# Row scatters placed behind key and query features, loads moved off ScalarE, statistics four chunks ahead, six weight buffers

**Trace summary.** One profiled execution on the slowest core, in us unless ns is written; L12 is line 12 of the kernel. 1 busy time (PEld: TensorE's weight loads), 2 busy tenths in 40 slices (PEclk: granted clock), 3 DMA queues, 4 the chain that ended last, 5 costly groups with the idle time before them and its releaser, 6 DMA issues. The chain is left out here.

```text
span 227.5 us, 6689 instructions
## 1 busy us (share of the span) xinstructions
PE 198.3 (87%) x2267; PEld 159.3 (70%) x2267; DVE 130.9 (58%) x420; ACT 124.0 (55%) x293; POOL 141.7 (62%) x165
## 2 busy tenths in 40 slices
PE   0399899589999999999999999999999999999930
PEld 0256466456666666666666666999999999999930
DVE  5737735959876667665665575345544455444420
ACT  3167797345654455544555565856666666666600
POOL 1847863022267777777777711018888888888885
PEclk9999999969999999999999999999999999999995
DMA  4945999950011111111112654168999999999331
GB/s 128 286 127 150 200 132 288 303 133 1 4 38 60 55 48 43 58 61 58 54 58 69 201 128 146 48 214 166 179 205 204 211 210 200 211 205 208 58 35 9
DMA packets 32191, 29.53 MB, mean 130 GB/s; under 512 B 5504, under 2 KB 24480, under 8 KB 32160
## 3 DMA queue, kind: packets, MB, share of 16 engines
q1 hardware_dynamic: 24752, 24.14, 40.6%
q0 software_dynamic: 6640, 4.24, 13.7%
q10 hardware_dynamic: 768, 0.74, 1.1%
HBM read 20.17 MB, written 11.49 MB: 139 GB/s over the span
## 5 line engine op out<-in xcount | busy, mean ns | idle before, releaser
L397 POOL DMA_INDIRECT out<-k_all,slots_all x39 | 61.0, 1563 | 25.4 <-DVE k_all L938 18.4
L715 ACT ACTIVATE q_all<-feat,w_slot 128x128 f32<-128x128 f32 x156 | 44.6, 369 | 28.4 <-PE feat L563 17.1
L372 POOL DMA_INDIRECT sorted_x<-rows_all,place_i x32 | 31.7, 990 | 15.6 <-PE kv_bank L471 8.4
L563 PE MATMUL feat<-v_all,w_slot 128*128 128x128 f32 x312 | 41.3, 275 | 0.0
L563 PEld LDWEIGHTS feat<-v_all,w_slot 128*128 128x128 f32 x312 | 38.0, 192 | 0.1
L672 ACT ACTIVATE k_feat<-feat 128x1024 f32<-128x1024 f32 x16 | 16.4, 1025 | 28.0 <-PE feat L449 28.0
L861 DVE TENSOR_SCALAR q_feat<-feat 128x1024 f32<-128x1024 f32 x16 | 19.6, 1225 | 16.2 <-PE feat L460 16.1
L679 ACT ACTIVATE q_feat<-feat 128x1024 f32<-128x1024 f32 x16 | 16.4, 1026 | 19.0 <-PE feat L460 19.0
L328 POOL TENSOR_SCALAR rows_all<-x_all,meanvar,rstd 128x128 f32<-128x128 f32 x23 | 18.7, 822 | 11.7 <-DVE rstd L747 11.7
L854 DVE TENSOR_SCALAR k_feat<-feat 128x1024 f32<-128x1024 f32 x16 | 19.6, 1224 | 10.6 <-PE feat L449 10.6
L460 PE MATMUL feat<-q_all,rw_bd 32*128 32x256 f32 x256 | 19.0, 411 | 7.4 <-DVE k_feat L854 7.4
(11 more groups left out here) (118 smaller groups left out, 313.0 us busy)
## 6 DMA issues: line engine op xcount, KB each, us to landing
w_slot<-w1x SPq DMA_DIRECT2D x39, 258.0 KB
sorted_x<-ones_f SPq DMA_DIRECT2D x1, 2535.0 KB, 17.6
x_all<-in_x SPq DMA_DIRECT2D x8, 256.0 KB, 3.8
w1x<-in_w SPq DMA_DIRECT2D x1, 2048.0 KB, 24.2
out<-res SPq DMA_DIRECT2D x16, 128.0 KB, 1.7
slots_all<-sorted_x SPq DMA_DIRECT2D x23, 65.0 KB
out<-k_all,slots_all POOLq DMA_INDIRECT x39
slots_all<-sorted_x SPq DMA_DIRECT2D x1, 520.0 KB, 5.8
```

Of the source, the lines that this page charges most:

```text
L372: pool.indirect_dma_start(sorted_x, bass.IndirectOffsetOnAxis(ap=place_i[:, t:t + 1], axis=0), rows_all[:, t, :], None).then_inc(x_moved, 16)
L397: pool.indirect_dma_start(out_rows, bass.IndirectOffsetOnAxis(ap=slot_rows[j % SLOT_RING][:, D + 1:XW].bitcast(I32), axis=0), y_sb[j % Y_R ...
L563: ins = pe.matmul(bank[:, a * P:(a + 1) * P], w1_slot[j % W1_RING][:, a * P:(a + 1) * P], xsT[j % X_RING][:, :], start=True, stop=True)
L715: act.activation(hidden_T[j % H_RING][:, a * P:(a + 1) * P], hid_bank[j % HID][:, a * P:(a + 1) * P], ACT.Gelu, bias=w1_slot[j % W1_RING][ ...
```

**Old kernel.**

- time, median of 3 runs: 228.54 us
- profiled execution: time / span: 229.5 us / 227.5 us
- TensorE busy (matmul): 198.3 us, 87%
- GpSimd busy: 141.7 us, 62%
- VectorE busy: 130.9 us, 58%
- ScalarE busy: 124.0 us, 55%
- mean granted TensorE clock: 0.979
- 39 indirect DMAs of `put`: 61.0 us, 1563 ns each
- 32 indirect DMAs of `move`: 31.7 us, 990 ns each

**Reference program.**

```python
xn = layernorm(x)                                # (16, 256, 128)
# attention: 16 heads of 8, 64 features a head
q, k, v = heads(xn, Wq, bq), heads(xn, Wk, bk), heads(xn, Wv, bv)
qp = relu(q @ rw) + 1e-6;  kp = relu(k @ rw) + 1e-6
kv = einsum('bhsf,bhsd->bhfd', kp, v)
norm = einsum('bhsf,bhf->bhs', qp, kp.sum(axis=2))
attn = (einsum('bhsf,bhfd->bhsd', qp, kv) / (norm + 1e-6)) @ Wo + bo
# experts: top1 of 8, gate = p1 / (p1 + p2)
p = softmax(xn @ wr + br)
ffn = gate * (gelu(xn @ w1[top1] + b1[top1]) @ w2[top1] + b2[top1])
return x + attn + ffn
```

**Change tried.** The order of several instructions changes and two sizes.

- GpSimd's scatters of rows: before, they stood at the end of a step behind `kf_ps`, `qf_ps` and `kv_ps` of the batch after next, one behind each. Now two stand directly behind `kf_ps` and one behind `qf_ps` of the step.
- Six small loads move from ScalarE's list to SyncE's, behind the loads of `rw`.
- Chunk 0 is normalised by VectorE alone (`NORM[0] = 0`; the number is GpSimd's share of four tiles); its queries and keys are projected ahead of the turning of chunk 1.
- Row statistics and deviations run four chunks ahead instead of three; the table load for Exp comes after the last projection.
- TensorE does 20 transposes of the identity ahead of the first rows and 4 behind them.
- The ring of first-layer expert weights has six buffers instead of four, and all six are loaded ahead of the last stores.

```diff
@@ -35,16 +35,18 @@
 RT = 8
 AHEAD = 16
 PARTS = [(0, 2), (2, 8), (8, AHEAD)]
-MOVES = {b: 3 for b in range(3, 13)} | {13: 2}
+FIRST_MOVES = 4
+KF_MOVES = {i: 2 for i in range(FIRST_MOVES, 15)}
+QF_MOVES = {i: 1 for i in range(FIRST_MOVES, 14)}
 SLOT_RING = AHEAD
 Y_RING = 16
 R_RING = 4
-W1_RING = 4
+W1_RING = 6
 X_RING = 4
 H_RING = 4
 HID = 3
 REGS = 3
-NORM = [2] + [3] * (CHUNKS - 1)
+NORM = [0] + [3] * (CHUNKS - 1)
 WX = I + IB
 LN_EPS = 1e-5
 EPS = 1e-6
@@ -237,6 +239,9 @@
                 sp.dma_start(x_all[:, CB * c:CB * (c + 1), :],
                              x_b[CB * c:CB * (c + 1)].rearrange("b p n -> p b n")).then_inc(x_in[c], 16)
 
+            def every_row(v):
+                return bass.AP(v.tensor, v.offset, [[0, P]] + [list(d) for d in v.ap])
+
             load_x(0)
             sp.dma_start(wq_sb[:, :], Wq).then_inc(wts_in, 16)
             sp.dma_start(wk_sb[:, :], Wk).then_inc(wts_in, 16)
@@ -251,6 +256,12 @@
             sp.wait_ge(zeroed, 1)
             for h in range(H):
                 sp.dma_start(rw_bd[h * DK:(h + 1) * DK, (h % GH) * F:(h % GH + 1) * F], rw[h]).then_inc(rw_in, 16)
+            sp.dma_start(bias_v, every_row(bv)).then_inc(vro_in, 16)
+            sp.dma_start(bias_r, every_row(br)).then_inc(vro_in, 16)
+            sp.dma_start(bias_o, every_row(bo)).then_inc(vro_in, 16)
+            sp.dma_start(b1_in[:, :], b1.rearrange("e (a n) -> (e a) n", n=P)).then_inc(b1_loaded, 16)
+            sp.dma_start(b2_all[:, :], every_row(b2.rearrange("e d -> (e d)"))).then_inc(b2_in, 16)
+            sp.dma_start(wo_sb[:, :], Wo).then_inc(wo_in, 16)
             sp.wait_ge(ones_made, 1)
             sp.dma_start(sorted_x.rearrange("(j p) w -> p j w", p=P),
                          strided(ones_f[:, :], [(0, SLOTS), (1, XW)])).then_inc(filled, 16)
@@ -297,10 +308,8 @@
             load_x_part(2)
             for b in range(NBATCH - 5, NBATCH - 1):
                 store_res(b)
-            load_w1(W1_RING)
-            load_w1(W1_RING + 1)
             store_res(NBATCH - 1)
-            for j in range(W1_RING + 2, SLOTS):
+            for j in range(W1_RING, SLOTS):
                 load_w1(j)
                 if j + 2 >= AHEAD and j + 2 < SLOTS:
                     load_slot(j + 2)
@@ -329,7 +338,6 @@
                                              meanvar[:, t, 0:1], rstd[:, t:t + 1], ALU.subtract, ALU.mult)
                 ins.then_inc(xn_ready, 1)
 
-            normalise(0)
             then(pool.iota(rank_i[:, :, :], [[0, RT], [-1, E]], base=E, channel_multiplier=0))
             pool.tensor_copy(rank_w[:, :, :], rank_i[:, :, :]).then_inc(rank_ready, 1)
             for c in range(1, 4):
@@ -373,24 +381,31 @@
                                         rows_all[:, t, :], None).then_inc(x_moved, 16)
 
             pool.wait_ge(vro_in, 16 * 3)
-            for b in range(2):
-                spread_v(b)
+            spread_v(0)
             pool.wait_ge(xn_dve, CHUNKS)
             pool.wait_ge(bits_ready, 1)
             moved = [0]
-            for b in range(NBATCH):
-                out_bias(b)
-                if b + 2 < NBATCH:
-                    spread_v(b + 2)
-                add_out_bias(b)
-                if b == 3:
+
+            def moves(n):
+                for t in range(n):
+                    move(moved[0])
+                    moved[0] += 1
+
+            for i in range(NBATCH):
+                if i == FIRST_MOVES:
                     pool.wait_ge(placed, 2)
                     pool.wait_ge(filled, 16)
                     pool.wait_ge(mask_ready, 9)
-                for n in range(MOVES.get(b, 0)):
-                    pool.wait_ge((kf_ps, qf_ps, kv_ps)[n], b + 2)
-                    move(moved[0])
-                    moved[0] += 1
+                pool.wait_ge(kf_ps, i + 1)
+                moves(KF_MOVES.get(i, 0))
+                if i >= 1:
+                    out_bias(i - 1)
+                if i + 1 < NBATCH:
+                    spread_v(i + 1)
+                pool.wait_ge(qf_ps, i + 1)
+                moves(QF_MOVES.get(i, 0))
+                add_out_bias(i)
+            out_bias(NBATCH - 1)
 
             def put(j):
                 pool.wait_ge(y_ready, j + 1)
@@ -409,19 +424,22 @@
         @block.tensor
         def _(pe):
             def turn_rows(c):
-                pe.wait_ge(xn_ready, c + 1)
+                due(pe, xn_ready, c)
                 pe.wait_ge(xn_dve, c + 1)
                 due(pe, xnT_ready, c - 1)
                 for n in range(CT):
                     ins = pe.transpose(xnT_bank[c % 2][:, n * P:(n + 1) * P], rows_all[:, c * CT + n, 0:D], ident[:, :])
                 ins.then_inc(xnT_ps, 1)
 
-            def project(c):
+            def project_qk(c):
                 s = c % 2
                 pe.wait_ge(xnT_ready, c + 1)
                 due(pe, qk_saved, 2 * c - 2)
                 pe.matmul(q_bank[s], wq_sb[:, :], xnT[s][:, :], start=True, stop=True).then_inc(qk_ps, 1)
                 pe.matmul(k_bank[s], wk_sb[:, :], xnT[s][:, :], start=True, stop=True).then_inc(qk_ps, 1)
+
+            def project_v(c):
+                s = c % 2
                 for h in range(CB):
                     due(pe, v_saved, 2 * c - 1 + h)
                     for k in range(K):
@@ -430,13 +448,23 @@
                                         start=True, stop=True)
                     ins.then_inc(v_ps, 1)
 
+            def keep_warm(n):
+                for t in range(n):
+                    pe.transpose(xnT_bank[1][:, (t % CT) * P:(t % CT + 1) * P], ident[:, :], ident[:, :])
+
             pe.wait_ge(consts_ready, 2)
+            keep_warm(20)
             turn_rows(0)
+            keep_warm(4)
             pe.wait_ge(wts_in, 16 * 6)
             for c in range(CHUNKS):
+                if c == 0:
+                    project_qk(c)
                 if c + 1 < CHUNKS:
                     turn_rows(c + 1)
-                project(c)
+                if c > 0:
+                    project_qk(c)
+                project_v(c)
 
             def k_features(b):
                 s = b % 2
@@ -617,9 +645,6 @@
             act.wait_ge(eps_ready, 1)
             act.activation(warm[:, :], ln_eps[:, :], ACT.Sqrt)
 
-            def every_row(v):
-                return bass.AP(v.tensor, v.offset, [[0, P]] + [list(d) for d in v.ap])
-
 
             def deviation(c):
                 act.wait_ge(mv_ready, c + 1)
@@ -644,26 +669,24 @@
 
             deviation(0)
             deviation(1)
-            act.dma_start(bias_v, every_row(bv)).then_inc(vro_in, 16)
-            act.dma_start(bias_r, every_row(br)).then_inc(vro_in, 16)
-            act.dma_start(bias_o, every_row(bo)).then_inc(vro_in, 16)
-            act.dma_start(b1_in[:, :], b1.rearrange("e (a n) -> (e a) n", n=P)).then_inc(b1_loaded, 16)
-            act.dma_start(b2_all[:, :], every_row(b2.rearrange("e d -> (e d)"))).then_inc(b2_in, 16)
-            act.dma_start(wo_sb[:, :], Wo).then_inc(wo_in, 16)
+            save_xnT(0)
             deviation(2)
             act.wait_ge(wts_in, 16 * 6)
-            save_xnT(0)
             for c in range(CHUNKS):
+                if c == 0:
+                    save_qk(c, 0)
                 if c + 1 < CHUNKS:
                     save_xnT(c + 1)
-                save_qk(c, 0)
+                if c > 0:
+                    save_qk(c, 0)
                 save_qk(c, 1)
-                if c == CHUNKS - 3:
-                    act.activation(warm[:, :], ln_eps[:, :], ACT.Exp)
+                if c == 0:
+                    deviation(3)
                 for h in range(CB):
                     save_v(c, h)
-                if c + 3 < CHUNKS:
-                    deviation(c + 3)
+                if c + 4 < CHUNKS:
+                    deviation(c + 4)
+            act.activation(warm[:, :], ln_eps[:, :], ACT.Exp)
 
             def k_relu(b):
                 s = b % 2
@@ -792,15 +815,15 @@
             then(dve.tensor_scalar(head_mask[:, 0:F], head_mask[:, F:P], -1.0, 1.0, ALU.mult, ALU.add))
             dve.tensor_scalar(den_eps[:, :], bit_f[:, 1:2], EPS, None, ALU.mult).then_inc(bits_ready, 1)
 
-            for c in range(3):
+            for c in range(4):
                 row_stats(c)
                 row_scale(c)
                 normalise(c)
             for c in range(CHUNKS):
-                if c + 3 < CHUNKS:
-                    row_stats(c + 3)
-                    row_scale(c + 3)
-                    normalise(c + 3)
+                if c + 4 < CHUNKS:
+                    row_stats(c + 4)
+                    row_scale(c + 4)
+                    normalise(c + 4)
                 if c % 2 == 1:
                     find_top(c // 2)
                     if c + 1 < CHUNKS:
```

**Effect.** The kernel now needs 4.5% less time.

The changed kernel takes 218.24 us, median of 4 runs (217.91 to 219.09), against 228.51 us (228.49 to 228.83, 4 runs) before: ratio 0.9553, 95% interval 0.9523 to 0.9583, or 10.3 us less. The forecast was 219.3 us.

A forecast was written before the change was run, and what follows sets the result against it. Bounds: TensorE, ScalarE and waits for GpSimd's rows in the first stage, the round between TensorE and the relu engines in the second, GpSimd's 39 additions at the end. 228.5 - 2.3 - 3.7 - 3.2 = 219.3 us, range 215.5 to 224.5.

The forecast's parts named there:

- The scatters, forecast 3.7 us: Second stage: a scatter across the key features' end holds back TensorE's signal 0.45 us in 10 steps; new places gain 3.7 us.
- The fear that the second scatter behind the key features would hold back other signals: Second stage: the second scatter may still hold back the signal of the attention outputs or of the output projection.
- The strongest way to a slower kernel: Second stage: second scatter also delays the relu's signal to TensorE, 1.2 us in 11 steps, 13 us, about 232 us; slower 0.09.
- the two other terms: The forecast gains outside the second stage: 2.3 us in the first stage and 3.2 us at the end.
- The end, forecast 3.2 us: Third stage: with the last store ahead of weight loads, GpSimd's first addition comes about 3.2 us sooner against TensorE's work.
- The first stage, forecast 2.3 us: First stage: most of TensorE's waits for GpSimd's rows go and the first turned chunk comes about 2 us sooner; 2.3 us gained.
- GpSimd's 2.4 us for each chunk: First stage: GpSimd's time for each chunk, claimed still to pace the first chunks.
- the Exp table load: First stage: a 1.28 us load, claimed to stand now right ahead of the first key features.

**Why the prediction was right.**

The forecast was a sum of three gains, 2.3 + 3.7 + 3.2 us, and 219.3 us; 218.24 us was measured. The main cause of the 10.3 us is that three waits of different stages went, each of which lay on the way to the end, while no engine's work became shorter: TensorE waited for GpSimd's rows in the first stage, scatters held up the hand-over from TensorE to the relu in the second, and the first addition of the third waited for the last store. Put back alone, the first stage cost 5.0 us, the places of the scatters 4.0 us, and the buffers with the order of the last store 2.1 us. The total came closer than its parts: one gain was put 1.9 us too small and another 0.5 us too large, and these misses partly cancel, which is luck.

**The scatters, forecast 3.7 us: right, and shown.** The prediction read from two distances in the trace (3.17 and 2.72 us from key to query features, with and without a scatter across the end of the key features) that a scatter makes TensorE's signal late by 0.45 us a step, and took off a little for new places. Between batch 4 and the third stage the trace became 3.72 us shorter, and steps fell from 6.29 to 5.87 us. With all 32 scatters replaced by ordinary operations of the same length at their old places the step was 5.84 us and the same stretch 4.6 us shorter than before, so the placement hides 3.7 of the 4.6 us that the scatters cost. The fear that the second scatter behind the key features would hold back other signals came true (the residual began 1.47 us behind its matmuls instead of 0.75, the relu of the queries 1.70 us instead of 1.21), but these had slack. The strongest way to a slower kernel, a late relu signal to TensorE for 13 us, did not occur: the query features follow the end of VectorE's relu by 0.21 us, with the second scatter starting at that moment. The sum given for it does not come out as worded: with the two other terms it is 228.5 - 2.3 - 3.2 + 13 = 236 us, and 232 us needs the scatters' 3.7 us as well.

"A scatter makes the signal late" is too simple, though. Over the steps and kernels the relu began up to 0.84 us late, by where the scatter lay. With the scatters put back there was one step with a scatter at its old place and no delay, the relu of the queries began only 0.08 us late with a scatter still running, and in seven steps TensorE's own key matmuls took 0.4 us longer while the hand-over behind them was not late. In the changed kernel the relu of the queries is 0.46 us late behind a scatter whose record ended 0.24 us before the signal is usually seen. It is not the transfer that delays it: in the kernel before, a relu due at 88.30 us began at 88.90 us, its scatter was recorded from 87.57 to 88.53 us, and no DMA packet moved between 87.65 and 89.09 us. The page "Perfetto Trace Analysis" of the Trainium skill, in its section "DMA Instruction — SWDGE (GPSIMD)", says that the recorded end of such an instruction is the end of descriptor generation and not of the transfer. The trace agrees: the packets started at 89.10 us, 0.57 us behind that end. What in GpSimd's part of the scatter delays the signal stays open.

**The end, forecast 3.2 us: right in mechanism, 0.5 us too large.** The end is set by 39 additions of GpSimd every 1.87 us, and the first of them waited for the last store. It now stands 1.5 us behind its rows instead of 4.2 us, 2.7 us gained, and with four buffers and two loads ahead of the store it stood 3.9 us behind and the kernel lost 2.1 us. The prediction let the addition begin about 1 us behind its rows. The store was issued 1.06 us sooner against TensorE's work, as forecast, but the time from its issue to the first addition fell from 4.3 us only to 2.7 us, where the forecast needed about 2.1. That TensorE's slots take 1.89 us and so give little of the lead away was right: the additions never had to wait for rows again (the narrowest gap, late in the stage, was 0.8 us), and from the first to the last took 70.99 us before and 71.13 us after. So 0.8 us is an estimate of what a still sooner first addition could win while the slots stay as they are.

**The first stage, forecast 2.3 us: right in direction, mis-sized.** It gained 4.2 us up to the first key features. The prediction expected most of TensorE's 3.9 us of waits to go and a start about 2 us sooner, but counted only 2.3 us, because GpSimd's 2.4 us for each chunk would still pace the first ones and the Exp table load would stand right ahead of the first key features. These two cost less than it allowed for. GpSimd held TensorE up in only two chunks, for 0.2 and 0.7 us, where before there were four waits, 3.9 us in all. With the statistics set back to three chunks ahead the waits of 1.2 and 0.4 us in the middle returned, the stage ended 2.6 us later, and the kernel took 221.15 us. The table load did fall where it was feared, but cost little: the first query features followed the key features by 2.98 us instead of 2.76, 0.2 us. The other 1.7 us are the sooner start: the first projection began at 8.69 us instead of 11.41, of which the second chunk, behind the 0.2 and 0.7 us of waiting for GpSimd's rows, kept 1.76 us (13.69 instead of 15.45). Which of the loads off ScalarE, the first chunk on VectorE and the extra transposes brought it was not separated.

**What no term had.** From the first key features to batch 4 the profiled execution gained 0.6 us more. Before and after, this stretch took 23.7 and 23.1 us at a mean granted clock of 0.93. At a granted clock of 1.00 (2.4 GHz) it took 22.3 us both with the first stage put back and with only the statistics put back, and 22.8 us with four buffers. So it moves by about 1 us with the granted clock and by up to 0.5 us without, and its 0.6 us are not counted for the change.

**What to carry to other kernels.**

Look in the timeline at what another engine does while a signal is on its way, not only at who waits for whom: the same matmuls handed over 1.21 us behind their start or up to 2.05 us, by where GpSimd's scatter lay. Put such a DMA right behind the signal that starts a long operation of the consumers, and keep the issuing engine's list short enough that its waits still decide where it falls; 0.9 us more work in a step cost 5.1 us. Put a small store on which the last chain of work hangs ahead of the loads in its queue; here that, with two more buffers, was worth 2.1 us. In a stage whose rows are prepared by several engines in turn, try one more chunk of lead before making anything faster; here it was worth 3.3 us.

**What was not expected of the hardware.**

An indirect DMA of GpSimd can delay signals from TensorE to ScalarE and VectorE alike. Start of the matmuls to start of the relu, in steps where the consumer was free:

| GpSimd in the meantime (us from the start of the matmuls) | relu begins |
|---|---|
| nothing, or an ordinary operation from 0.27 to 1.22 | 1.21 |
| scatter from 0.47 to 1.43 (kernel before, keys) | 1.80 |
| scatter from 0.25 to 1.28 (kernel before, queries) | 1.55 |
| scatter from 0.49 to 1.45 (scatters put back, keys, once) | 1.21 |
| scatter from 0.85 to 1.81, another until 0.09 before the start (scatters put back, keys) | 1.55, matmuls themselves 0.37 longer |
| scatter from 0.73 to 1.76 (scatters put back, queries) | 1.29 |
| second scatter of a pair from 0.00 to 0.96 (changed kernel, queries) | 1.67 |
| second scatter of a pair from 0.43 to 1.39 (changed kernel, queries, once) | 2.05 |

In all rows but the one with the longer matmuls, the next group of matmuls started 1.08 us behind this one, so TensorE itself went on at its pace and only the hand-over was late. In that row it started 1.45 us behind. The row of 1.80 and the row of 1.21 with a scatter have it at nearly the same place, so the place alone does not decide; what else does is open.

The trace of the kernel before tells the instruction from its transfer (first the timeline; then stretches, with the busy time of each engine, the granted clock, the share of the DMA engines and GB/s):

```profile
87.09 1.15 PE L449 MATMUL feat<-rw_bd,k_all 32*128 32x256 f32 x16
...
87.57 0.96 POOL L372 DMA_INDIRECT sorted_x<-rows_all,place_i  x1 [0.84 <-PE kv_bank L471]
...
88.90 1.02 ACT L672 ACTIVATE k_feat<-feat 128x1024 f32<-128x1024 f32 x1 [1.86 <-PE feat L449]
...
core 0: us, PE busy (x) PEld busy (x) DVE busy (x) ACT busy (x) POOL busy (x), PEclk, DMA share, GB/s
87.65:89.09 1.44, 1.44 (x28) 0.60 (x20) 0.56 (x5) 0.19 (x1) 1.28 (x3) 1.00 0.00 0
89.10:89.45 0.35, 0.35 (x6) 0.28 (x3) 0.35 (x1) 0.35 (x1) 0.35 (x1) 1.00 0.52 178
```

The relu, due at 88.30 us, began at 88.90 us, and the packets of the scatter moved only from 89.10 us on. In six of the ten steps of that kernel with a late relu of the keys, no DMA packet at all moved between the moment it was due and its start. So GpSimd's part of the scatter makes the signal late and not the moving of the data.

The page "SBUF — State Buffer" of the Trainium skill, in its section "Who interferes with whom", states that a DMA never contends with a compute engine and that TensorE and ScalarE never wait for another engine at their ports. The pace of the matmuls agrees with it in all rows but one. The late hand-over to ScalarE is a cost beside it, of 0.1 to 0.8 us, and what held TensorE up in that one row no run here shows.
